# Node tiles in quads instead of triples, and the MLP layers placed anew among the edge batches of a graph network kernel

## The chip, the cores and the metric

The kernel runs on one core of a Trainium2 chip, in one launch. Inputs and outputs lie in the chip's memory. The metric is the device time of one execution in microseconds (us). All values are 32-bit floats, and every matmul runs in that type.

## What is computed

`x` has 6250 rows (nodes) of 256 features. There are 100000 edges, each with 256 features and a receiver `dst`, and the edges come sorted by `dst`. Two blocks follow one another:

```python
aggr = segment_sum(edge_attr, dst, num_segments=6250)
h = relu(concat([layernorm(x), aggr]) @ W1 + b1)
h = relu(h @ W2 + b2)
x = x + h @ W3 + b3
# attention over 64 slices per head, 8 heads
sw = softmax(((layernorm(x) @ W_x + b_x) @ W_slice + b_slice) / temperature)   # per head
token = einsum(fx_mid, sw) / sum(sw)          # fx_mid = layernorm(x) @ W_fx + b_fx
x = x + attention_of_tokens(token) spread back by sw @ W_out + b_out
```

The first block needs the sum over all edges of a node before its first layer can take that node in. The second block needs the new `x`.

## The kernel before

The order of each engine's work is written out by hand, with semaphores between the engines.

**Edge batches.** The edges come in 100 chunks of about 1 MB, two chunks to a batch, so there are 50 batches (0 to 49). SyncE (SP) issues the loads (L426) into a ring of four chunks, two batches. A chunk's slot is loaded again once TensorE (PE) has used the chunk. In a batch PE sums the edges of each group into a window of 32 nodes by matmuls with one-hot weights that VectorE (DVE) makes (L1288). ScalarE (ACT) copies the sums out (L731), PE turns them by transposes (L1318, `turn`), and DVE adds them into `agg` (L1035). `turn` stands at the end of a batch in PE's order.

**Node side.** `x` is cut into 49 tiles of 128 nodes. Sixteen triples of tiles (`X_TILES = 3`) are loaded with batches 0 to 15 (L475). Each triple passes through layernorm (DVE L960, GpSimd (POOL) L609 to L614, ACT L702), PE transposes (L1391), an ACT copy (L707), the part of the first layer that needs no edges (L1400) and an ACT copy (L712) over the next three batches. In `batch` on PE, triple b-3 is in L1400 and triple b-2 in L1391. POOL adds `b3` to each triple right after its layernorm (L619).

**MLP.** From batch 20 on, each batch holds one unit of the MLP, placed by the tables `L1_AT`, `L2_AT` and `L3_AT`: a first layer over 512 nodes (L1323, 8 matmul instructions of 512 columns), a second layer (L1329, likewise) or a third layer over one triple (L1408, 12 instructions of 256 columns, whose stationary operand is read from `hid` with a step of three words). With 11, 10 and 9 units, all of the batches 20 to 49 are taken. A first layer may run once no later edge can reach its nodes. So that this holds for any input, windows are clamped from below, and edges that fall out set a flag. The `far` branch (`pe.If`, L1430, and its like on DVE, ACT and SP) then computes again. With this input it is not taken.

**After the batches** come the rest of the MLP (seven triples and the last tile, from L1490 on), the folding of attention weights (L1472, L1480, L1486), and then `soft_step` over 49 tiles: logits (L1534), softmax on DVE, POOL and ACT, and token sums (L1543). POOL computes the second layernorm's scale in steps (`rstd`, L639 to L645; the power on L643), one of them inside `soft_step` for the last seven tiles, whose statistics DVE takes at the steps in `LATE_AT`. Then the attention over tokens and `project` (L1630), which writes the result by triples.

This is how a third layer reads its operand:

```python
def of_triple(columns, a):
    return columns.rearrange("p (n a) -> p a n", a=X_TILES)[:, a, :]
```

## Time and profile before

| | us |
|---|---|
| median of 3 runs | 617.09 (616.53 to 617.28) |
| the profiled execution, own time | 617.23 |
| its span, first to last instruction | 615.4 |
| PE busy in the span | 588.2 |
| DVE busy | 375.8 |
| ACT busy | 349.7 |
| POOL busy | 227.4 |

The span is 1.83 us shorter than the execution's own time. Busy time of PE is modelled and says little by itself: a matmul that waits in the pipeline counts as busy. In the rows below, a start time less the start time before it is the better measure. The span has three parts: the edge batches up to about 304 us, the rest of the MLP up to about 345 us, and from there the attention block.

### The profile page before, as it was taken

The page shows a single profiled execution, that of the slowest core. Times are in us where ns is not written, and L with a number is a line of the kernel's source. Part 1 is how long each engine was busy: PE and PEld are TensorE (multiplying, and loading weights), DVE is VectorE, ACT ScalarE, POOL GpSimd, SP SyncE. Part 2 cuts the span into 40 slices and gives each one's busy share as a digit, 9 for nine tenths or more (in the row PEclk, how much of TensorE's full clock was granted, in tenths as well). Part 3 has the DMA queues.
Part 4 walks back from the last instruction along what each step waited for, and adds up shares of the span by engine and source line. Part 5 has one row for each costly group of instructions (what it writes and reads, how often), then busy time and mean ns, then how long its engine had stood idle before and what let it go on. Part 6 is the DMA issues. An engine that isn't in the chain of part 4 may idle for free.

```text
span 615.4 us, 11229 instructions
## 1 busy us (share of the span) xinstructions
PE 588.2 (96%) x3335; PEld 344.7 (56%) x3335; DVE 375.8 (61%) x1044; ACT 349.7 (57%) x498; POOL 227.4 (37%) x287
## 2 busy tenths in 40 slices
PE   5799999989999999999899999999999998999998
PEld 2455555545655555454578543433433434888886
DVE  6845545435667656656456899988888886322222
ACT  5245655622121221322125699989999985777773
POOL 4345565600000000000043566676666663695000
PEclk9689999999999999999999999999999999999999
DMA  8999999999999999999204265655556553011112
GB/s 327 404 411 404 418 419 419 391 382 385 391 368 386 365 371 378 354 374 358 63 28 92 44 118 109 112 97 113 109 111 119 111 112 69 27 77 77 77 77 84
DMA packets 101853, 140.47 MB, mean 228 GB/s; under 512 B 82763, under 2 KB 83745, under 8 KB 89141
## 3 DMA queue, kind: packets, MB, share of 16 engines
q1 hardware_dynamic: 101669, 139.72, 66.7%
q8 instruction: 20, 0.33, 0.2%
q10 hardware_dynamic: 144, 0.26, 0.2%
q14 instruction: 20, 0.16, 0.1%
HBM read 114.29 MB, written 6.40 MB: 196 GB/s over the span
## 4 chain that ended last, share of the span: by engine, by line
PE 76%; DMA 16%; DVE 2%; issue 2%; SPq 1%; ACT 1%; POOL 1%; ACTq 0%; DVEq 0%; POOLq 0%
DMA ring_mem<-edges_in 16%; PE ps L1630 14%; PE ps L1288 13%; PE ps L1534 12%; PE ps L1543 11%; PE ps L1408 7%; PE ps L1329 7%; PE ps L1323 7%; PE ps L1318 2%; PE ps L1400 1%; SPq L426 1%; DMA big<-side 1%; ACT ring_mem L786 0%; DVE ring_mem L1164 0%; DVE ring_mem L1166 0%
## 5 line engine op out<-in xcount | busy, mean ns | idle before, releaser
L1035 DVE TENSOR_TENSOR big<-big,ps 128x64 f32 x319 | 70.8, 222 | 97.4 <-PE ps L1318 50.2
L1288 PE MATMUL ps<-ring_mem,side 128*32 128x256 f32 (+1 forms) x1596 | 103.7, 398 | 14.4 <-DMA ring_mem<-edges_in 14.4
L1534 PE MATMUL ps<-side,ring_mem 128*128 128x512 f32 x196 | 93.7, 600 | 2.1 <-ACT ring_mem L786 2.1
L1288 PEld LDWEIGHTS ps<-ring_mem,side 128*32 128x32 f32 (+1 forms) x1596 | 51.8, 113 | 50.1 <-issue 24.9
L1630 PE MATMUL ps<-side,ring_mem 128*128 128x256 f32 x360 | 77.9, 379 | 0.0
L1630 PEld LDWEIGHTS ps<-side,ring_mem 128*128 128x128 f32 x360 | 68.4, 190 | 9.3
L670 POOL TENSOR_TENSOR ring_mem<-ring_mem 128x512 f32<-128x512 f32 x48 | 61.2, 1275 | 28.8 <-DVE ring_mem L1178 28.8
L731 ACT ACTIVATE side<-ps 128x512 f32<-128x512 f32 (+1 forms) x50 | 25.5, 510 | 81.1 <-PE ps L1288 81.1
L866 ACT ACTIVATE ring_mem<-big 128x1024 uint16 (+1 forms) x45 | 60.6, 1358 | 15.6 <-PE ps L1630 15.6
L632 POOL MEMSET ring_mem<- 128x128 f32 x1 | 0.2, 204 | 177.3 <-PE ps L1288 177.3
L1534 PEld LDWEIGHTS ps<-side,ring_mem 128*128 128x128 f32 x196 | 34.2, 189 | 52.8 <-issue 27.3
L663 POOL TENSOR_TENSOR ring_mem<-ring_mem 128x512 f32<-128x512 f32 x49 | 51.5, 1051 | 31.0 <-DVE ring_mem L1166 31.0
L1239 DVE TENSOR_TENSOR x_sb<-ps,x_sb 128x256 f32 (+1 forms) x49 | 20.8, 424 | 64.2 <-PE ps L1630 61.2
L793 ACT ACTIVATE side<-ring_mem 128x1024 uint16<-128x1024 uint16 x49 | 51.7, 1056 | 1.4 <-DVE ring_mem L1176 0.8
L1408 PE MATMUL ps<-first_sb,big 128*128 128x256 f32 x196 | 47.1, 389 | 1.7 <-issue 1.7
L1543 PE MATMUL ps<-ring_mem,xn 128*128 128x512 f32 x100 | 47.5, 598 | 0.1
L1400 PE MATMUL ps<-ln_t,first_sb 128*128 128x384 f32 (+1 forms) x136 | 47.2, 490 | 0.0
L1543 PE MATMUL ps<-ring_mem 128*128 128x512 f32 x96 | 45.7, 598 | 0.6 <-DVE ring_mem L1178 0.6
L1408 PEld LDWEIGHTS ps<-first_sb,big 128*128 128x128 f32 x196 | 42.2, 251 | 6.6 <-issue 6.3
L1323 PE MATMUL ps<-big,side 128*128 128x512 f32 (+1 forms) x104 | 45.2, 579 | 0.0
L1329 PE MATMUL ps<-big,side 128*128 128x512 f32 (+1 forms) x104 | 45.1, 578 | 0.0
L1164 DVE TENSOR_TENSOR ring_mem<-ps,side 128x512 f32<-128x512 f32 x49 | 33.9, 692 | 18.0 <-PE ps L1534 17.6
(144 smaller groups left out, 832.7 us busy)
## 6 DMA issues: line engine op xcount, KB each, us to landing
ring_mem<-edges_in SPq DMA_DIRECT2D x99, 1024.0 KB, 7.4
x_sb<-x_in SPq DMA_DIRECT2D x16, 384.0 KB, 5.7
result<-x_sb SPq DMA_DIRECT2D x16, 384.0 KB
ring_mem<-ring_mem SPq DMA_TRANSPOSE x49, 2.4
big<-side SPq DMA_TRANSPOSE x49, 3.1
side<-later_w_in SPq DMA_DIRECT2D x1, 512.0 KB, 6.8
ring_mem<-edges_in SPq DMA_DIRECT2D x2, 256.0 KB, 4.9
ring_mem<-L_ffn_W_x_in SPq DMA_DIRECT2D x2, 256.0 KB, 3.1
```

What stands on the lines that cost most here:

```text
L670: pool.tensor_tensor(sw_sum, sw_sum, soft[:, (s - 1) % UNROLL, :], ALU.add).then_inc(sw_summed, 1)
L793: act.activation(halves[:, s % 2], words(soft[:, (s - 2) % UNROLL, :]), ACT.Copy).then_inc(split_ready, 1)
L866: act.activation(words(stage[:, s, :]), sw_t[:, bass.ds(t, 1)].rearrange("p t h n -> p (t h) n"), ACT.Copy).then_inc(staged, 1)
L1035: dve.tensor_tensor(win, win, found[:, :, q * WINDOW:(q + 1) * WINDOW], ALU.add).then_inc(groups_added, 1)
L1288: return mm(ps[q * WINDOW:(q + 1) * WINDOW, SUM_BANKS[h], col:col + F], lhsT=hot[0:parts, h * 2 + j, t, :], rhs=ring8[0:parts, h * 2 + j, ...
L1323: last = mm(ps[:, bank + m, 0:n * P], lhsT=w1b_sb[:, k, m * P:(m + 1) * P], rhs=agg[:, k, bass.ds(i * 4 * P, n * P)], start=(k == 0), stop ...
L1329: last = mm(to, lhsT=w2_sb[:, k, m * P:(m + 1) * P], rhs=hid[:, k, bass.ds(i * 4 * P, cols)], start=(k == 0), stop=(k == KF - 1))
L1400: last = mm(ps[:, 6 + m, 0:n * P], lhsT=w1a_sb[:, k, m * P:(m + 1) * P], rhs=ln_t[:, k, 0:n * P], start=(k == 0), stop=(k == KF - 1))
L1408: last = mm(ps[:, bank + a // 2, (a % 2) * F:(a % 2 + 1) * F], lhsT=nodes if n == 1 else of_triple(nodes, a), rhs=w3_sb[:, k, :], start=(k ...
L1534: last = mm(ps[:, s % 2, :], lhsT=xn_t[:, s % 2, k, :], rhs=wc[:, k, :], start=(k == 0), stop=(k == KF - 1))
L1543: last = mm(ps[:, 4 + k, :], lhsT=rows[:, k * P:(k + 1) * P], rhs=soft[:, r, :], start=isinstance(t, int) and t == 3, stop=isinstance(t, i ...
L1630: last = mm(ps[:, s, 0:F], lhsT=rows, rhs=m_blk[:, j, :], start=(j == 0), stop=(j == PAIRS - 1))
```

## The change

- `x` comes in twelve quads of tiles (`X_TILES = 4`) with batches 0 to 11 instead of sixteen triples with batches 0 to 15. Everything in the node pipeline becomes a third wider and runs four times less often. The node pipeline ends with batch 15 instead of 19.
- The MLP starts at batch 16. Batches 17, 19, 21, 23 and 29 hold no MLP unit and no node work. Batches 16, 18 and 20 hold the first units of the three layers. From batch 22 on first and second layers stand where they stood. Third layers go by quads: eight of 16 instructions, instead of nine of 12. Their operand has a step of four words, and so have the outputs of the transposes L1391.
- The third layer of quad 8 and the second layer of chunk 10 are issued ahead of the `far` branch instead of behind it. After the batches three quads follow, quad 8 apart, in place of seven triples.
- The constant that clamps windows for the first unit of the first layer is made apart (`CLAMPED`), since that unit now stands below chunk 40.
- `b3` loses its own buffer: it is loaded into a slot of `xn` once the node pipeline is done with it, at batch 16, and POOL adds it afterwards, in one run over all quads. `later_w` is loaded with batch 12 instead of 3, `third_w` with batch 17 instead of 21.
- POOL's `rstd` runs in five steps (8, 28, 4, 4 and 5 tiles); two are inside `soft_step`, at steps 10 and 20. DVE takes nine tiles' statistics there, instead of seven.
- SP issues the first two transposes of rows (`turn_rows`) ahead of seven small weight loads.
- The result is written by quads.

```diff
-X_TILES = 3
-X_TRIPS = 10
+X_TILES = 4
+X_TRIPS = 8
...
-L1_AT = {20: 0, 22: 1, 26: 2, 30: 3, 33: 4, 36: 5, 39: 6, 41: 7, 44: 8, 46: 9, 49: 10}
-L2_AT = {21: 0, 24: 1, 27: 2, 31: 3, 34: 4, 37: 5, 40: 6, 42: 7, 45: 8, 47: 9}
-L3_AT = {23: 0, 25: 1, 28: 2, 29: 3, 32: 4, 35: 5, 38: 6, 43: 7, 48: 8}
-LATE_AT = (3, 5, 7, 9, 11, 13, 15)
+L1_AT = {16: 0, 22: 1, 26: 2, 30: 3, 33: 4, 36: 5, 39: 6, 41: 7, 44: 8, 46: 9, 49: 10}
+L2_AT = {18: 0, 24: 1, 27: 2, 31: 3, 34: 4, 37: 5, 40: 6, 42: 7, 45: 8, 47: 9}
+L3_AT = {20: 0, 25: 1, 28: 2, 32: 3, 35: 4, 38: 5, 43: 6, 48: 7}
+CLAMPED = 2 * (min(L1_AT) - 1)
+LATE_AT = (3, 5, 7, 9, 11, 13, 15, 17, 19)
...
-        b3_bc = sb("b3_bc", [P, F])[:, :]
+        b3_bc = xn[:, UNROLL - 1, :]
...
-                    sp.dma_start(b3_bc, b3.rearrange("(a n) -> a n", a=1).broadcast_to([P, F])).then_inc(b3_in, 16)
...
-                if isinstance(b, int) and b == 3:
+                if isinstance(b, int) and b == QUADS:
                     sp.dma_start(later_sb, later_w).then_inc(later_in, 16)
+                if isinstance(b, int) and b == QUADS + 4:
+                    sp.wait_ge(ln_tp, QUADS + 1)
+                    sp.dma_start(b3_bc, b3.rearrange("(a n) -> a n", a=1).broadcast_to([P, F])).then_inc(b3_in, 16)
...
+            ln_quad(0, X_TILES)
+            with pool.Fori(1, QUADS) as i:
+                ln_quad(i, X_TILES)
+            ln_quad(QUADS, 1)
             pool.wait_ge(b3_in, 16)
-            with pool.Fori(1, TRIPLES) as i:
-                ln_triple(i, X_TILES)
-                add_b3(i - 1, X_TILES)
...
+            pool.wait_ge(xn1_ready, TILES)
+            with pool.Fori(0, QUADS) as i:
+                add_b3(i, X_TILES)
...
-            rstd(0, 0, FIRST, FIRST)
+            pool.wait_ge(h1e_added, 2 * (L1_TILES + 1) + 1)
+            rstd(0, 0, FIRST_TILES, X_TILES * FAR_L3)
             pool.wait_ge(fold_t, 1)
             pool.memset(wqkv, 0.0).then_inc(late_clear, 1)
-            for i in range(L3_TRIPLES + 1, TRIPLES - 2):
-                rstd(i - L3_TRIPLES, i * X_TILES, X_TILES, i * X_TILES + X_TILES)
+            rstd(1, FIRST_TILES, X_TILES * FAR_L3 - FIRST_TILES, X_TILES * FAR_L3)
+            rstd(2, X_TILES * FAR_L3, X_TILES, X_TILES * FAR_L3 + X_TILES)
...
+                if isinstance(t, int) and t == LATE_AT[X_TILES - 1] + 1:
+                    rstd(RSTD_STEPS - 2, LATE_TILE, X_TILES, LATE_TILE + X_TILES)
                 if isinstance(t, int) and t == LATE_AT[-1] + 1:
-                    rstd(RSTD_STEPS - 1, LATE_TILE, TILES - LATE_TILE, TILES)
+                    rstd(RSTD_STEPS - 1, LATE_TILE + X_TILES, X_TILES + 1, TILES)
...
             run_batches(pe, batch)
+            pe.wait_ge(h2_ready, 2 * L2_TILES + H2_CREDIT)
+            pe.wait_ge(x2_ready, L3_QUADS)
+            full_layer3(L3_QUADS, 4)
+            layer2(MLP_CHUNKS - 2, 4 * P, [ps[:, m, :] for m in range(KF)])
 
             def far_chunk(c, steps, parts, loads):
...
             full_layer3(i + 1, 4)
             fold_transposes()
-            pe.wait_ge(h1e_added, 2 * MLP_CHUNKS + 1)
-            full_layer3(i + 2, 6)
             pe.wait_ge(h2_ready, 2 * (MLP_CHUNKS - 1) + H2_CREDIT)
             layer2(MLP_CHUNKS - 1, 4 * P, [ps[:, m, :] for m in range(KF)])
-            pe.wait_ge(wx_ready, KF)
-            layer2(MLP_CHUNKS, P, [ps[:, 2, m * P:(m + 1) * P] for m in range(KF)])
+            layer2(MLP_CHUNKS, P, [ps[:, 6, m * P:(m + 1) * P] for m in range(KF)])
+            fold_weights()
             pe.wait_ge(x2_ready, i + 2)
-            full_layer3(i + 3, 4)
+            full_layer3(QUADS - 2, 4)
+            fold_biases()
             pe.wait_ge(h2_ready, 2 * (MLP_CHUNKS + 1) + H2_CREDIT)
-            fold_weights()
-            pe.wait_ge(x2_ready, i + 3)
-            full_layer3(i + 4, 6)
-            fold_biases()
-            pe.wait_ge(x2_ready, i + 4)
-            full_layer3(TRIPLES - 2, 4)
```

## Rows read from the trace of the kernel before

**Rows 1.** Chain that ended last: start, duration (us), what; batches 8 to 10.
```profile
62.30 1.97 PE ps L1288 x32
65.06 9.01 DMA ring_mem<-edges_in
74.20 1.97 PE ps L1288 x32
```
**Rows 2.** Timeline, PE, batch 16 (start, duration in us, engine, line, operation).
```profile
109.86 1.93 PE L1288 MATMUL ps<-ring_mem,side 128*32 128x256 f32 x32 [0.34 <-DMA ring_mem<-edges_in]
111.73 2.85 PE L1400 MATMUL ps<-ln_t,first_sb 128*128 128x384 f32 x8
114.41 0.82 PE L1391 MATMUL ps<-ident,xn 128*128 128x128 f32 x6
115.38 1.93 PE L1288 MATMUL ps<-ring_mem,side 128*32 128x256 f32 x32
```
**Rows 3.** Stretches: length, busy by engine, PEclk, DMA share, GB/s.
```profile
85.00:108.00 23.00, 21.56 (x190) 13.53 (x189) 12.19 (x52) 13.94 (x28) 13.23 (x19) 1.00 1.02 420
112.00:155.00 43.00, 40.36 (x329) 22.91 (x329) 18.50 (x69) 14.48 (x27) 7.19 (x11) 1.00 0.97 384
```
**Rows 4.** Loads of `edges_in`, 105 to 150 us: issue to landing.
```profile
DMA to landing us min/median/max: 5.9/8.5/11.4
```
**Rows 5.** Timeline, PE, batch 20, and batches 22 to 25.
```profile
130.11 1.07 PE L1288 MATMUL ps<-ring_mem,side 128*32 128x256 f32 x16
...
144.13 1.93 PE L1288 MATMUL ps<-ring_mem,side 128*32 128x256 f32 x32
146.00 3.70 PE L1323 MATMUL ps<-big,side 128*128 128x512 f32 x8
149.53 0.60 PE L1318 MATMUL ps<-ident,side 128*128 128x128 f32 x4
150.06 1.93 PE L1288 MATMUL ps<-ring_mem,side 128*32 128x256 f32 x32
...
155.22 1.93 PE L1288 MATMUL ps<-ring_mem,side 128*32 128x256 f32 x32
...
161.15 1.07 PE L1288 MATMUL ps<-ring_mem,side 128*32 128x256 f32 x16
```
**Rows 6.** Timeline, PE, from batch 49 to the softmax loop.
```profile
297.29 3.14 PE L1288 MATMUL ps<-ring_mem,side 112*32 112x256 f32 x28
...
306.23 2.90 PE L1408 MATMUL ps<-first_sb,big 128*128 128x256 f32 x12 [1.73 <-issue]
...
344.74 1.88 PE L1534 MATMUL ps<-side,ring_mem 128*128 128x512 f32 x4
```
**Rows 7.** Timeline around POOL's late `rstd` step, POOL and PE.
```profile
399.38 1.49 POOL L643 TENSOR_TENSOR ring_mem<-ring_mem,half 128x7 f32<-128x7 f32 x1
...
406.16 1.98 PE L1534 MATMUL ps<-side,ring_mem 128*128 128x512 f32 x4 [1.19 <-ACT ring_mem L786]
```
**Rows 8.** Timeline, PE's weight loads of one third layer.
```profile
151.93 2.58 PEld L1408 LDWEIGHTS ps<-first_sb,big 128*128 128x128 f32 x12 [0.41 <-issue]
```
**Rows 9.** Timeline, ACT's copy of window sums in batch 49.
```profile
300.46 0.60 ACT L731 ACTIVATE side<-ps 128x512 f32<-128x512 f32 x1 [5.73 <-PE ps L1288]
```
**Rows 10.** Line L1430 on PE's sequencer: duration ns, start us.
```profile
L1430 PEldq COMPARE_BRANCH  x1: 4938/4938/4938, 301.1 to 301.1; - x1
```
**Rows 11.** POOL's additions of `b3`: count, busy us, mean ns, idle before.
```profile
L619 POOL TENSOR_TENSOR x_sb<-x_sb,b_bc 128x768 f32 (+2 forms) x17 | 30.1, 1772 | 1.6 <-ACT xn L702 1.4
```
**Rows 12.** Weight loads by form: count, busy us, mean ns, idle before.
```profile
L1408 PEld LDWEIGHTS ps<-first_sb,big 128*128 128x128 f32 x196 | 42.2, 251 | 6.6 <-issue 6.3 <-DVE x_sb L977 0.2
L1630 PEld LDWEIGHTS ps<-side 128*128 128x128 f32 x32 | 6.1, 190 | 0.8
L1261 PEld LDWEIGHTS ps<-ident,big 40*128 40x128 f32 x8 | 1.0, 214 | 0.0
```

More of the change, by code:

```diff
@@ L470, in batch @@
                                      ).then_inc(x_tail_in, 16)
-                    sp.dma_start(b3_bc, b3.rearrange("(a n) -> a n", a=1).broadcast_to([P, F])).then_inc(b3_in, 16)
-                if what == "x" and before(b, TRIPLES):
+                if what == "x" and before(b, QUADS):
                     if past(b, 1):
@@ L521, in _ @@
             with sp.If(far > 0):
-                sp.wait_ge(mv2_ready, X_TILES * L3_TRIPLES)
-                for i in range(L3_TRIPLES):
+                sp.wait_ge(mv2_ready, X_TILES * FAR_L3)
+                for i in range(FAR_L3):
                     sp.dma_start(tiles_of(i * X_TILES, X_TILES).rearrange("p t f -> p (t f)"), rows_of(x, i, X_TILES)
@@ L557, in turn_rows @@
                 sp.dma_start_transpose(x_turned[:, b], x_halves[:, b]).then_inc(x_landed[b], 16)
-            for t in range(TURN_AHEAD):
+            turn_rows(0, 0)
+            turn_rows(1, 1)
+            sp.wait_ge(late_clear, 1)
+            for n, w in enumerate((w_q, w_k, w_v)):
+                for hh in range(2):
+                    sp.dma_start(wqkv[hh * D:(hh + 1) * D, n, hh * D:(hh + 1) * D], w).then_inc(late_in, 16)
+            sp.dma_start(wfx_sb, w_fx.rearrange("(k p) n -> p k n", p=P)).then_inc(late_in, 16)
+            for t in range(2, TURN_AHEAD):
                 turn_rows(t, t % 2)
@@ L742, in evacuate @@
                     relu_two(L2_AT[b], 4 * P, [ps[:, bank_of(b) + m, :] for m in range(KF)])
-                if isinstance(b, int) and b == TRIPLES + 3:
+                if isinstance(b, int) and b == QUADS + 3:
                     far_reg.append(act.value_load(far_i[0:1, 0:1], min_val=0, max_val=1))
             run_batches(act, evacuate)
+            relu_two(MLP_CHUNKS - 2, 4 * P, [ps[:, m, :] for m in range(KF)])
             with act.If(far_reg[0] > 0):
@@ L759, in _ @@
                                    bias=b2_sb[:, 1:2]).then_inc(gen_h2, 1)
-            relu_two(MLP_CHUNKS - 2, 4 * P, [ps[:, m, :] for m in range(KF)])
             relu_one(MLP_CHUNKS - 1, 4 * P)
@@ L766, in _ @@
             relu_two(MLP_CHUNKS - 1, 4 * P, [ps[:, m, :] for m in range(KF)])
-            relu_two(MLP_CHUNKS, P, [ps[:, 2, m * P:(m + 1) * P] for m in range(KF)])
+            relu_two(MLP_CHUNKS, P, [ps[:, 6, m * P:(m + 1) * P] for m in range(KF)])
             def normalise(t, s):
@@ L939, in rest_of_table @@
                 dve.wait_ge(prep_v, into_bases(FOURS, FEW, CHUNK_GROUPS, 5, 304))
-                late = rel[:, TWOS:CHUNKS, :]
+                late = rel[:, CLAMPED:CHUNKS, :]
                 dve.wait_ge(prep_v, then(dve.tensor_scalar(below, late, 0.0, 8192.0, ALU.is_lt, ALU.mult)))
@@ L1038, in batch @@
                     far_flag()
-                if what == "x" and before(b, TRIPLES):
+                if what == "x" and before(b, QUADS):
                     dve.wait_ge(x_in, b * 16 + 16)
@@ L1443, in _ @@
                 pe.wait_ge(gen_relu, L1_TILES)
-                with pe.Fori(0, L2_TILES) as i:
+                with pe.Fori(0, FAR_L2) as i:
                     pe.wait_ge(gen_h2, i + 1)
@@ L1448, in _ @@
                     last.then_inc(gen_l2, 1)
-                pe.wait_ge(gen_h2, L2_TILES + 1)
-                for i in range(L3_TRIPLES):
+                pe.wait_ge(gen_h2, FAR_L2 + 1)
+                for i in range(FAR_L3):
                     if i > 0:
@@ L1453, in _ @@
                     third_layer(i, X_TILES, 2).then_inc(gen_l3, 1)
[L1454 to L1465 removed]
+                pe.wait_ge(gen_x2, FAR_L3)
             def fold_transposes():
@@ L1487, in fold_biases @@
                 last.then_inc(fold_t, 1)
-            i = L3_TRIPLES
-            pe.wait_ge(h2_ready, 2 * L2_TILES + H2_CREDIT)
-            pe.wait_ge(x2_ready, i)
-            full_layer3(i, 4)
-            layer2(MLP_CHUNKS - 2, 4 * P, [ps[:, m, :] for m in range(KF)])
+            i = L3_QUADS
             pe.wait_ge(groups_added, CREDIT + ALL_SUMS)
```

167 lines of the change are left out of this document (82 added, 85 removed).

## The prediction

> **What bounds the kernel now.** I read the chain that ended last first, then the starts of TensorE's (PE's) batches in the timeline, because the distance of two starts says more than PE's modelled busy time. In the chain the reader is to see loads of edges alternate with PE's window sums: from 62.30 to 74.20 two batches pass, 5.95 us each, with a 9.01 us load between them [rows 1]. PE alone would need less. From the start of batch 16 to that of batch 17, where nothing is waited for after the sums begin, it takes 5.52 us: 1.87 for the sums (111.73 - 109.86), 2.68 for L1400, 0.97 for six transposes of L1391 and the two of `turn` [rows 2]. So the batches with `x` are bound by the transfers, which run at 420 GB/s [rows 3]: two chunks of 1.05 MB take 5.0 us and a triple 0.94.
>
> Behind them the transfers are slower: 384 GB/s from 112 to 155 us [rows 3], or 5.46 us for two chunks. The first landing after an issue takes at least 5.9 us [rows 4]. A batch that starts when its second chunk lands frees its slots some 2.0 us later (its sums are 1.87); the chunk issued then lands at 7.9, the next 2.5 behind it at 10.4, and that serves the batch after the next. So pairs can't come closer than 5.2 us here, though the bytes need 5.0. The triple of `x` that stood in the queue covered this. From batch 22 on PE is the bound: 5.93 us with a first or second layer (144.13 to 150.06), 5.16 with a third layer over a triple (150.06 to 155.22), and batch 25 starts at 161.15 [rows 5]. Batch 49 starts at 297.29; PE then works until 304.50, stands 1.73 us at the `far` branch, and begins its last logits ahead of the softmax loop at 344.74 [rows 6]. That loop is PE's too, but for short waits around POOL's late `rstd`, one of 1.19 us [rows 7].
>
> **The change part by part.** I sum against the profiled execution's own 617.23 us.
>
> *1. Up to batch 25.* A quad adds a third to L1400: 512 columns as in L1323, whose eight instructions take 149.53 - 146.00 = 3.53 us [rows 5], against 2.68, +0.85; and two transposes of 0.97/8 = 0.12, +0.24. A batch with `x` becomes 5.52 + 1.09 = 6.61 us on PE, over the transfers' 5.0 + 1.25 = 6.25. So PE becomes the bound, in ten batches (4 to 13): 10 x (6.61 - 5.94) = +6.7. In front of them the first four quads bring 0.31 us of bytes more each, +1.25. Batch 14 (last full L1400, transposes of one tile) and 15 (one tile) need about 5.9 and 3.3 instead of 5.94 each, -2.7. Batch 16 then starts at about 109.86 + 5.3 = 115.2. From there the batches hold, in turn, a unit and nothing; a pair needs 5.93 + 2.4 (sums 1.87, `turn` 0.53 [rows 2, 5]) = 8.3 us of PE, and the transfers 10 to 11. So the transfers set the pace for nine pairs of chunks, with no `x` to cover the latency. At 5.46 each [rows 3] that is 49.1, with `third_w` and `b3` 1.0 (0.26 and 0.13 MB at 384 GB/s), less 0.9 since from batch 20 on sums begin with the first chunk (16 instructions at once in batch 20 [rows 5]): batch 25 starts at 164.4 instead of 161.15, **+3.3**. Lower end: 5.0 per pair, 160.3 (-0.9). Upper end: about 6 us for the five pairs issued by batches 15 to 19, 5.2 for the others, 166.1 (+5.0). I take the middle since its row is of the same stretch, and the queue is as shallow as there.
>
> *2. Batches 25 to 49.* Before, sixteen units and eight triples: 16 x 5.93 + 8 x 5.16 = 136.1. After, sixteen units, seven quads and one empty batch. A quad has four instructions more at 2.58/12 = 0.215 us [rows 8], +0.86, and I add 0.05 for the wider step: 6.07. The empty batch needs 1.87 of sums, ACT's copy of 0.60 [rows 9], which nothing covers there, 0.53 of `turn`, and some 0.3 between engines: 3.3. Sum 94.9 + 42.5 + 3.3 = 140.7, **+4.6** (3.8 without the waits in the empty batch; 6 if a load is late for it).
>
> *3. After the batches.* Remaining third layers fall from 22 tiles to 17: 5 x 4 x 0.215 = -4.3. The branch holds PE's sequencer for 4.94 us from 301.1 [rows 10], while PE's queue lasts only to 304.50. Now a quad (16 x 0.215 = 3.4) and a second layer (3.5) stand ahead of it, 6.9 us, which cover it: -1.7. If the sequencer, whose waits for the hidden layer come in between, is no earlier ahead of PE than now, the gap stays: 0. The seven small weight loads moved behind two row transposes on SP delay nobody by more than two issues. Sum **-5.8** with 0.2 for wider steps (-4.1 to -6.0).
>
> *4. Softmax loop.* One late step of seven columns (power 1.49 us) with a wait of 1.19 [rows 7] becomes two, of four and five. If each made the same wait, +1.2; if the shorter ones fit into POOL's pauses, -1.2. DVE's two more tile statistics lie beside PE's matmuls. I take **+0.5**, as the power's time hardly follows its columns.
>
> *5. At no cost.* The additions of `b3` (30.1 us over all triples [rows 11]) leave POOL's pipeline and run after batch 16 in POOL's idle time; the first third layer, in batch 20, comes before the last of them but waits only for its own quad. Uncovered, the first addition of about 2.4 us would be the price. `later_w` (1.25 us) falls into a batch bound by PE. `CLAMPED` is some small operations in the set-up. The last quad's output is issued before the last tile's, as the last triple's was.
>
> *6. Operands with a step of four words.* L1408's loads at step three take 251 ns, against 190 for a contiguous one, but matmuls still come every 0.215 us [rows 8, 12]: the longer load is hidden. A load at step four exists only at L1261, 214 ns with 40 rows [rows 12]. Bounds: nothing, or, if the 61 ns grow with the step (61 x 3/2 = 92) and none of the 31 more is hidden, 16 x 0.031 = 0.5 per quad, for twelve quads 6. I took 0.05 per quad, as the step that is there costs no pace.
>
> The Trainium skill ("SBUF — State Buffer", section "Specifications (TRN2)") states that SBUF is read in lines of 16 bytes, that full rate needs two hits in a line, and that each crossing to a new line costs. By it a step of four words is worse than three. The longer load agrees with it; the unchanged pace doesn't show it. It also states ("PSUM — Partial Sum Buffer", "Specifications (TRN2)") that non-contiguous PSUM patterns slow matmuls significantly; L1391 writes at step three, and eight transposes, six of them such, come in 0.97 us, so the trace speaks against it here.
>
> **Sum.** 3.3 + 4.6 - 5.8 + 0.5 = +2.6, or 619.8 us; the median stands 0.14 below the profiled execution, so **619.7**.
>
> **Rivals.**
> *A, an exchange.* The transfers keep 420 GB/s after the `x` stage, as they do within it. Part 1 is then about 0 instead of +3.3 (161.3): 616.4 to 617.5. For it: 23 us at the full rate. Against it: the latency [rows 4] and the 43 us behind.
> *B, faster.* Each step at its good end: PE has collected a lead in the stage with `x`, loads are never late (-0.9), the empty batch has no wait (3.8), everything after the batches is hidden (-6.0), the late steps fit (0): sum -3.1, 614.0 to 615.5. For it: PE's idle time at the branch is really removed, and 0.4 us in each batch with `x`. Against it: four empty batches return that time.
> *C, slower still, by the loads.* Step four costs 0.5 per quad in full, on top of the forecast, +5.4: 625. It decides as soon as one load takes longer than the 0.215 us that its matmuls come in. For it: the load at step three is 61 ns longer than a contiguous one. Against it: the unchanged pace at step three. (The rule on lines of 16 bytes in the Trainium skill, "SBUF — State Buffer", would have it so.)
> *D, the branch is not covered.* +1.7 on the forecast: 621.4. The sequencer waits for the activations of chunk 10, whose first layer ends only with batch 49.
>
> **How the numbers follow.** A measurement of this kernel can't tell less than some 0.2%, 1.2 us, from no change. Chances: forecast 0.36, A 0.23, B 0.23, C 0.09, D 0.09. Faster by over 1.2: B and a little of A, 0.25. Same: most of A and the forecast's lower edge, 0.25. Slower: 0.50. The range leaves out the half of B below 614.5 and most of C: 614.5 to 623.5. Most of the chance of a loss or gain lies in part 1.
>
> **What would show each step.** Batches 5 to 13 start 6.6 us apart without waits for `edges_in`. Batches 17 to 24 wait for it; batch 25 starts at 164.4 (161 by A, 160 by B). From there to batch 49 it is 140.7. From the end of batch 49 to the logits ahead of the loop it is 34.4 instead of 40.2, with no gap at the branch (D: 36.1). L1408 comes every 0.215 us (C: 0.245). In the loop two waits near tiles 10 and 20 replace the one. I am wrong if transfers hold 5.0 us per pair without `x`, or if the empty batches let them get so far ahead that later stalls, which I don't see, vanish.

## The result, and where the time went

| | before | changed |
|---|---|---|
| median of 4 runs, us | 616.81 (615.5 to 617.28) | 628.66 (626.35 to 629.08) |
| ratio | 1 | 1.0196, 95% interval 1.0174 to 1.0218 |
| profiled execution, own time and span | 617.23, 615.4 | 628.36, 626.0 |

The change makes the kernel about 2% slower (1.7 to 2.2%), 12 us. The forecast was 619.7, 2.6 us slower, with 623.5 as the upper end. The span splits at the same places as in the prediction:

| part of the span, us | before | changed | difference | predicted |
|---|---|---|---|---|
| up to the start of batch 25 | 161.15 | 167.47 | +6.32 | +3.3 |
| batch 25 to batch 49 | 136.14 | 143.95 | +7.81 | +4.6 |
| batch 49 to the last logits ahead of the loop | 47.45 | 43.65 | -3.80 | -5.8 |
| from there to the end | 270.66 | 270.93 | +0.27 | +0.5 |
| sum | 615.4 | 626.0 | +10.6 | +2.6 |

So the first three parts were each about 2 to 3 us worse than forecast. (The changed kernel's lines stand a little lower than the old ones: L1302 for L1288, L1414 for L1400, L1405 for L1391, L1422 for L1408, L1337 and L1343 for L1323 and L1329.)

**The stage with `x` went at the predicted pace.** Timeline of TensorE (PE), the window sums of batches 10 and 11, where the kernel before has 5.95 us per batch [rows 1]:

```profile
78.24 1.93 PE L1302 MATMUL ps<-ring_mem,side 128*32 128x256 f32 x32
84.83 1.93 PE L1302 MATMUL ps<-ring_mem,side 128*32 128x256 f32 x32
```

They are 6.59 us apart (predicted 6.61) and no wait for `edges_in` stands in brackets: PE has become the bound. Batch 16 starts at 115.26 (predicted 115.2), but that is in part luck: two errors cancel. The first four quads, put at +1.25 us, did not delay batch 4 in these two profiles (38.48 us, 38.59 before). And batch 15 took 4.74 us instead of the 3.3 of the forecast, since batch 16 waits 1.50 us for its load.

**Batches 16 to 25 did not.** The same timeline behind it:

```profile
115.26 1.93 PE L1302 MATMUL ps<-ring_mem,side 128*32 128x256 f32 x32 [1.50 <-DMA ring_mem<-edges_in]
...
120.98 1.93 PE L1302 MATMUL ps<-ring_mem,side 128*32 128x256 f32 x32
...
126.75 3.64 PE L1302 MATMUL ps<-ring_mem,side 128*32 128x256 f32 x32 [2.81 <-DMA ring_mem<-edges_in]
130.32 4.74 PE L1343 MATMUL ps<-big,side 128*128 128x512 f32 x8
...
135.21 1.93 PE L1302 MATMUL ps<-ring_mem,side 128*32 128x256 f32 x32
```

Two things show. PE waits 2.81 us for a load of edges ahead of batch 18. Then the same 32 matmuls take 3.64 us instead of 1.93. The view of stretches says why (columns: length, then busy time of PE, PE's weight loads, DVE, ACT and POOL with their instructions, granted clock, DMA share, GB/s):

```profile
115.00:126.00 11.00, 8.09 (x76) 3.98 (x76) 8.53 (x11) 1.71 (x3) 10.25 (x5) 0.98 1.02 398
126.00:133.00 7.00, 6.25 (x36) 2.93 (x37) 5.57 (x7) 0.38 (x1) 7.00 (x4) 0.54 0.86 314
133.00:145.00 12.00, 10.20 (x88) 6.45 (x87) 10.70 (x14) 2.25 (x4) 12.00 (x5) 1.00 0.94 358
```

After PE's idle time in batch 17 its granted clock averages 0.54 from 126 to 133 us: most of that time it is at the lower of its two levels, 1.2 GHz. The transfers run at 314 to 398 GB/s, where [rows 3] have 384. And DVE and POOL are busy nearly throughout, which they are not in the kernel before (18.50 and 7.19 of 43 us [rows 3]). Groups of instructions between 121 and 146 us (POOL's to 147) show the one-hots of DVE and POOL's additions of `b3`:

```profile
L899 DVE TENSOR_TENSOR side<-iota_w,rel 128x256 f32<-128x256 f32 x8 | 17.3, 2203 | 1.5 <-PE ps L1302 1.5
L1051 DVE TENSOR_TENSOR big<-big,ps 128x64 f32 x16 | 3.5, 219 | 1.6
L626 POOL TENSOR_TENSOR x_sb<-x_sb,xn 128x1024 f32 (+1 forms) x11 | 25.6, 2365 | 0.0
```

A one-hot takes 2.2 us, as long as one of POOL's additions beside it, where it takes 0.42 without them (run without_b3). DVE's sums into `agg`, which read one operand from PSUM, keep their 0.22 us.

**A batch with a quad** is 6.36 us long (311.42 - 305.06), not 6.07. Timeline of PE, batch 48:

```profile
305.06 1.93 PE L1302 MATMUL ps<-ring_mem,side 112*32 112x256 f32 x32
306.93 4.13 PE L1422 MATMUL ps<-first_sb,big 128*128 128x256 f32 x16
310.89 0.60 PE L1332 MATMUL ps<-ident,side 128*128 128x128 f32 x4
311.42 3.14 PE L1302 MATMUL ps<-ring_mem,side 112*32 112x256 f32 x28
```

and the loads of its stationary operand, from the page (251 ns for a step of three in [rows 12]):

```profile
L1422 PEld LDWEIGHTS ps<-first_sb,big 128*128 128x128 f32 x196 | 46.8, 327 | 4.2 <-issue 4.0
```

**The empty batch 29** takes 3.23 us, as predicted (3.3), but batch 31, two later, takes 7.16 instead of 5.93:

```profile
192.05 1.93 PE L1302 MATMUL ps<-ring_mem,side 128*32 128x256 f32 x32
195.28 2.01 PE L1302 MATMUL ps<-ring_mem,side 128*32 128x256 f32 x32
...
201.29 1.93 PE L1302 MATMUL ps<-ring_mem,side 128*32 128x256 f32 x32
204.41 3.67 PE L1343 MATMUL ps<-big,side 128*128 128x512 f32 x8 [1.18 <-ACT big L729]
...
208.45 1.93 PE L1302 MATMUL ps<-ring_mem,side 128*32 128x256 f32 x32
```

Two batches' sums and a quad's statistics reach DVE in the time of one and a half. Its addition of batch 30's first layer comes late, ACT's relu behind it, and the second layer waits 1.18 us.

**After the batches** the cover of the branch works. Where the kernel before has a gap of 1.73 us [rows 6], the quad follows the last transposes at once, in the timeline of PE:

```profile
318.02 0.60 PE L1332 MATMUL ps<-ident,side 128*128 128x128 f32 x4
318.46 4.02 PE L1422 MATMUL ps<-first_sb,big 128*128 128x256 f32 x16
322.32 3.60 PE L1343 MATMUL ps<-big,side 128*128 128x512 f32 x8
...
355.07 1.98 PE L1541 MATMUL ps<-side,ring_mem 128*128 128x512 f32 x4 [1.21 <-ACT ring_mem L796]
```

The last row is new: the logits of tile 2 wait 1.21 us. Timeline of SyncE (SP), which issues the transposes of rows (L556) that they need:

```profile
341.40 2.62 SPq L556 DMA_TRANSPOSE ring_mem<-ring_mem  x2
344.06 1.23 SPq L563 DMA_DIRECT2D ring_mem<-L_ffn_W_q_in  x2
345.34 1.24 SPq L563 DMA_DIRECT2D ring_mem<-L_ffn_W_k_in  x2
346.62 1.23 SPq L563 DMA_DIRECT2D ring_mem<-L_ffn_W_v_in  x2
347.89 0.59 SPq L564 DMA_DIRECT2D ring_mem<-L_ffn_W_fx_in  x1
348.60 10.92 SPq L556 DMA_TRANSPOSE ring_mem<-ring_mem  x4
```

The seven small loads stand between the second and the third transposition and hold SP for 4.5 us.

### The profile page after: what moved, and what is told of

The parts are those of the page before. It is cut to its first block, busy times and chain, and to the rows that moved or that the text cites. A ratio compares the mean times of both kernels' runs of the same rounds, so it can differ in the third digit from the quotient of the medians.

```text
span 626.0 us, 10926 instructions
## 1 busy us (share of the span) xinstructions
PE 594.1 (95%) x3303; PEld 340.4 (54%) x3303; DVE 389.0 (62%) x1035; ACT 347.6 (56%) x486; POOL 222.7 (36%) x264
## 4 chain that ended last, share of the span: by engine, by line
PE 74%; DMA 14%; DVE 4%; SPq 2%; ACT 2%; issue 2%; POOL 1%; DVEq 0%; ACTq 0%; POOLq 0%
PE ps L1636 14%; DMA ring_mem<-edges_in 13%; PE ps L1302 12%; PE ps L1541 11%; PE ps L1550 10%; PE ps L1343 6%; PE ps L1422 6%; PE ps L1337 5%; PE ps L1414 5%; PE ps L1332 2%; PE ps L1405 1%; DMA big<-side 1%; DVE ring_mem L1179 1%; DVE ring_mem L1181 1%; DVE ring_mem L1193 1%
## 5 line engine op out<-in xcount | busy, mean ns | idle before, releaser
L1302 PE MATMUL ps<-ring_mem,side 128*32 128x256 f32 (+1 forms) x1596 | 105.6, 402 | 14.9 <-DMA ring_mem<-edges_in 14.7
L1302 PEld LDWEIGHTS ps<-ring_mem,side 128*32 128x32 f32 (+1 forms) x1596 | 49.6, 114 | 54.2 <-issue 22.8
L899 DVE TENSOR_TENSOR side<-iota_w,rel 128x256 f32<-128x256 f32 x100 | 54.5, 586 | 5.7 <-PE ps L1302 4.7
L1422 PE MATMUL ps<-first_sb,big 128*128 128x256 f32 x196 | 50.0, 407 | 0.0
L1422 PEld LDWEIGHTS ps<-first_sb,big 128*128 128x128 f32 x196 | 46.8, 327 | 4.2 <-issue 4.0
L1343 PE MATMUL ps<-big,side 128*128 128x512 f32 (+1 forms) x104 | 46.1, 588 | 1.2 <-ACT big L729 1.2
L1414 PE MATMUL ps<-ln_t,first_sb 128*128 128x512 f32 (+1 forms) x104 | 45.6, 581 | 0.0
L1337 PE MATMUL ps<-big,side 128*128 128x512 f32 (+1 forms) x104 | 45.2, 579 | 0.0
```

The source lines that it names most:

```text
L899: dve.tensor_tensor(hot[:, b], iota_w[:, :].unsqueeze(1).broadcast_to(shape), where.unsqueeze(2).broadcast_to(shape), ALU.is_equal).then_i ...
L1302: return mm(ps[q * WINDOW:(q + 1) * WINDOW, SUM_BANKS[h], col:col + F], lhsT=hot[0:parts, h * 2 + j, t, :], rhs=ring8[0:parts, h * 2 + j, ...
L1337: last = mm(ps[:, bank + m, 0:n * P], lhsT=w1b_sb[:, k, m * P:(m + 1) * P], rhs=agg[:, k, bass.ds(i * 4 * P, n * P)], start=(k == 0), stop ...
L1343: last = mm(to, lhsT=w2_sb[:, k, m * P:(m + 1) * P], rhs=hid[:, k, bass.ds(i * 4 * P, cols)], start=(k == 0), stop=(k == KF - 1))
L1414: last = mm(ps[:, 6 + m, 0:n * P], lhsT=w1a_sb[:, k, m * P:(m + 1) * P], rhs=ln_t[:, k, 0:n * P], start=(k == 0), stop=(k == KF - 1))
L1422: last = mm(ps[:, bank + a // 2, (a % 2) * F:(a % 2 + 1) * F], lhsT=nodes if n == 1 else of_quad(nodes, a), rhs=w3_sb[:, k, :], start=(k = ...
```

## The experiments

Ratios are to the kernel before, with 95% intervals; the changed kernel has 1.0196. The place of batch 25 is given as its distance from the start of batch 15, both from the timeline, since the first batches differ by up to 2 us from run to run. The changed kernel has 57.0 us there (167.47 - 110.52). In other runs that leave this stretch as it is (step_1, step_mix, loads_first) it is 55.5 to 58.2, so one profile tells this distance only to a bit over 1 us. The prediction had 52.5 (164.4 - 111.9); batch 15 itself came 1.4 us sooner than it said.

**1. The step of the operand.** step_1 and step_mix.

```diff
-  lhsT=nodes if n == 1 else of_quad(nodes, a)
+  lhsT=nodes if n == 1 else nodes[:, a * P:(a + 1) * P]                    # step_1
+  lhsT=... nodes[:, o:o + s * (P - 1) + 1:s]   with s = i % 4 + 1, o = a % s   # step_mix
```

> The changed kernel, but each third layer of a quad reads its operand as plain contiguous columns (it then computes with the wrong rows; the amount of work is the same). Theory 'the wide step slows the weight loads': sixteen loads of a quad fall from 3.83 us to 16 x 0.215 = 3.44, a batch with a quad from 6.36 to about 5.97, and twelve quads give back 12 x 0.39 = 4.7 us: about 624. Rival 'the quad is slow for another reason' (its PSUM banks, its moving operand): the sixteen stay at 3.8 us and the time stays at 628.7 within 1.

> The changed kernel, but the third layers read their operand with a step of one, two, three and four words in turn (quads 0 and 4: one; 1 and 5: two; 2 and 6: three; 3 and 7: four; it then computes with the wrong rows). One profile gives the cost of each step. Theory 'the load is hidden until it is longer than the matmuls come': loads of about 190, 220, 250 and 327 ns, spacing 0.215 us for one, two and three and 0.239 only for four. Rival 'the cost grows evenly with the step': 0.215, 0.223, 0.231 and 0.239.

step_1: 624.67 us, ratio 1.0133 (1.0071 to 1.0195); a batch with a quad takes 5.95 us. The interval overlaps the changed kernel's, so the price rests on the traces here and on the two runs of experiment 9. step_mix, timeline of the weight loads of quads 0 to 3, steps one to four:

```profile
139.51 3.32 PEld L1422 LDWEIGHTS ps<-first_sb,big 128*128 128x128 f32 x16 [0.41 <-issue]
168.00 3.33 PEld L1422 LDWEIGHTS ps<-first_sb,big 128*128 128x128 f32 x16 [0.41 <-issue]
185.82 3.44 PEld L1422 LDWEIGHTS ps<-first_sb,big 128*128 128x128 f32 x16 [0.41 <-issue]
208.25 3.83 PEld L1422 LDWEIGHTS ps<-first_sb,big 128*128 128x128 f32 x16 [0.41 <-issue]
```

Single loads take 190, 196, 252 and 330 ns, and the batches with quads 5.95, 5.96, 6.02 and 6.36 us. So steps one and two cost the same, three 0.07 us per quad and four 0.41; twelve quads at step four lose 4.9. The starts of the single loads in this trace show how: behind the first two of a quad they follow one another every 0.216 us at steps one, two and three, and every 0.235 at step four. Step three loses its little at the first two loads. The theory of step_mix held, then: a load of 252 ns still hides behind the matmuls, one of 330 doesn't, and the cost does not grow evenly with the step. The Trainium skill ("SBUF — State Buffer", section "Specifications (TRN2)") states that SBUF is read in lines of 16 bytes and needs two hits in a line for full rate. The lengths of the four loads agree with it: at a step of two words, two hits per line, a load is hardly longer (196 ns), and at a step of four, one hit, it is the longest (330).

**2. Loads issued earlier.** twos32. With four groups per chunk instead of two from batch 16 on, PE finishes one chunk before it starts the other, so that the first slot comes free by itself.

```diff
-TWOS = 40
+TWOS = 32
...
```

> The changed kernel, but the chunks with two groups end at chunk 32 instead of 40, so that in batches 16 to 19 each chunk's slot comes free by itself, the first one some 1.1 us after the batch starts instead of 2.0. Theory 'the pairs of batches 18 to 21 came 6 to 7 us apart because their loads are issued too late to follow the one before': they come about 5.3 us apart, batch 25 starts 3 to 5 us sooner than 167.5, and the time falls to about 625 (two more transposes in each of four batches, 0.2 us each, lie in idle time). Rival 'the transfers of this stretch are slowed by something else' (vector engines, the small loads): spacing and batch 25 unchanged within 1 us, time 628 to 629.

629.2 us, 1.0222 (1.0176 to 1.0268): no gain. But the load of batch 25 landed at 163.34 instead of 167.71, at 416 to 423 GB/s between 116 and 141 us. The first half of the theory held, then; PE did not profit, as its timeline shows:

```profile
135.33 1.07 PE L1302 MATMUL ps<-ring_mem,side 128*32 128x256 f32 x16 [0.89 <-DVE side L899]
...
149.99 3.67 PE L1337 MATMUL ps<-big,side 128*128 128x512 f32 x8 [1.85 <-issue]
...
158.42 0.66 PE L1332 MATMUL ps<-ident,side 128*128 128x128 f32 x4 [2.46 <-ACT side L741]
```

The first row waits for a one-hot beside POOL's additions. The other two come after the last addition (145.5 us) and wait for DVE, whose work has piled up: the first layer takes in DVE's sums, and ACT's copy stands behind a relu that waits for DVE's addition. Without the additions (twos32_without_b3, below) no wait for ACT or DVE up to batch 25 is longer than 0.94 us.

**3. The additions of `b3`.** without_b3 leaves them out of the changed kernel, twos32_without_b3 out of twos32.

```diff
-            with pool.Fori(0, QUADS) as i:
-                add_b3(i, X_TILES)
-            add_b3(QUADS, 1)
+            pool.memset(row_no[:, :], 0.0).then_inc(xb3_ready, QUADS + 1)
```

> The changed kernel without the additions of b3 (it leaves b3 out; POOL only signals). While they run (121 to 147 us, 2.36 us each), DVE's one-hots (L899) take 2.2 us instead of 0.42. Theory 'the blocked DVE is on the path': one-hots of about 0.42 us, batch 25 starts 2 us or more before 167.5, and the time is 626 or less. Rival 'PE waits for the transfers at the same time anyway': one-hots fall to 0.42 us, but batch 25 and the time stay within 1 us of 167.5 and 628.7.

> The kernel of the run twos32 (slots freed singly from batch 16 on) without the additions of b3 (it leaves b3 out). In twos32 the pair of batch 25 landed at 163.3 instead of 167.7, but the batch started at 166.6, after waits for one-hots and for DVE's sums. Theory 'the gain of the earlier transfers was lost to the blocked DVE': no such waits, batch 25 starts at 163 to 164.5 and the time is about 625.5. Rival 'TensorE's low clock took it': waits for DVE vanish, but stretches at half clock remain and batch 25 stays after 165.5.

without_b3: 627.48 us, 1.0197 (1.0169 to 1.0224). Batch 25 comes at 54.7 us in its profile, but the runs show no gain; late loads and the low clock remain (0.66 from 126 to 131 us). The one-hots are short again:

```profile
L897 DVE TENSOR_TENSOR side<-iota_w,rel 128x256 f32<-128x256 f32 x8 | 3.0, 421 | 7.5 <-PE ps L1300 7.5
```

twos32_without_b3: 623.78 us, 1.0133 (1.0109 to 1.0158), batch 25 at 52.4. Stretches of PE:

```profile
121.00:126.00 5.00, 2.75 (x44) 1.00 1.01 424
126.00:131.00 5.00, 5.00 (x36) 1.00 1.01 415
131.00:136.00 5.00, 3.31 (x52) 1.00 1.01 405
136.00:141.00 5.00, 4.98 (x33) 1.00 1.01 418
```

Transfers are at full rate and the clock stays up (1.00). So each of the two causes hides the other: removed alone, neither gives anything that the runs can tell; together they give 0.6%, some 4 us. This run leaves `b3` out altogether; what complete kernels gain stands under 7 and 9.

**4. The clock.** hold_clock and hold_clock_half put idle matmuls into empty batches.

```diff
+                if isinstance(b, int) and b in (17, 19, 21, 23):
+                    if b == 17:
+                        pe.wait_ge(h1x_ready, 2 * (QUADS + 1))
+                    keep_busy(4, 4, bank_of(b))        # hold_clock_half: keep_busy(2, 4, bank_of(b))
                 turn(b, h, groups)
```

> The changed kernel with 1.8 us of idle matmuls in the empty batches 17, 19, 21 and 23, so that TensorE is not idle there while it waits. Theory 'the low clock of 126 to 133 us is a cost of its own': batch 18's sums fall from 3.64 to 1.87 us and its second layer from 4.7 to 3.5, batch 25 starts 2 us sooner and the time is about 626.5. Rival 'the transfers set the pace, and the slow sums only use up waiting time': granted clock 1.0 there, but batch 25 and the time within 1 us of 167.5 and 628.7.

> The run hold_clock with half of its idle matmuls: there they took 3.7 us in each empty batch instead of the 1.8 that I had reckoned, which bound the batches by themselves. Now about 1.85 us in batches 17, 19, 21 and 23. Theory 'the low clock is a cost of its own': no stretch at half clock after batch 17, batch 25 at 165.5 or before, time about 626.5. Rival 'the transfers set the pace': batch 25 and the time within 1 us of 167.5 and 628.7, whatever the clock.

hold_clock: 634.31 us, 1.029 (1.0228 to 1.0351). My dose was wrong, the matmuls took 3.7 us and bound the batches by themselves. hold_clock_half: 629.06 us, 1.0205 (1.0178 to 1.0233). Its stretches:

```profile
116.00:121.00 5.00, 2.93 (x28) 0.50 0.90 367
121.00:126.00 5.00, 5.00 (x22) 0.84 0.65 236
126.00:131.00 5.00, 5.00 (x59) 1.00 0.85 328
131.00:136.00 5.00, 5.00 (x38) 1.00 0.90 357
```

Behind batch 17 the clock stays at 1.00, and still batch 25 is at 58.5 us and the time as it was. But of these 58.5 us batch 15 took 7.5, where it took 4.7 in the changed kernel, and the clock had already fallen in batch 16, both ahead of the first idle matmuls. So this run tells only that a full clock from 126 us on gains nothing that the time shows. What the low clock of the changed kernel costs apart from the waits that lead to it stays open.

**5. The branch alone.** before_branch: the kernel before, with the third layer 9 and the second layer 10 moved ahead of the branch on PE, ACT and DVE.

```diff
             run_batches(pe, batch)
+            pe.wait_ge(h2_ready, 2 * L2_TILES + H2_CREDIT)
+            pe.wait_ge(x2_ready, L3_TRIPLES)
+            full_layer3(L3_TRIPLES, 4)
+            layer2(MLP_CHUNKS - 2, 4 * P, [ps[:, m, :] for m in range(KF)])
```

> The kernel before, with one part of the change alone: third layer 9 and second layer 10 stand ahead of the far branch, triples and tables as they were. Theory 'they cover the branch': no gap of 1.73 us, 1.5 to 1.7 us faster than before (ratio 0.9973). Rival 'the sequencer reaches the branch that much later, and the gap only moves': a gap of 1 us or more behind the second layer, ratio 0.999 to 1.001.

614.41 us, 0.9974 (0.9954 to 0.9993), and in PE's timeline no gap:

```profile
303.71 0.60 PE L1320 MATMUL ps<-ident,side 128*128 128x128 f32 x4
304.15 2.82 PE L1410 MATMUL ps<-first_sb,big 128*128 128x256 f32 x12
```

This part of the change is a gain of 1.6 us (0.4 to 2.8), as forecast.

**6. The small loads.** loads_first puts the seven loads ahead of `turn_rows(0, 0)` again.

```diff
-            turn_rows(0, 0)
-            turn_rows(1, 1)
             sp.wait_ge(late_clear, 1)
...
-            for t in range(2, TURN_AHEAD):
+            for t in range(TURN_AHEAD):
```

> The changed kernel, but SP issues the seven small weight loads ahead of all transposes of rows again, as the kernel before does. In the changed kernel the third transposition is issued at 348.6 us, behind the loads (344.1 to 348.5), and the logits of tile 2 then wait 1.21 us for ACT. Theory 'the moved loads delay the softmax loop': the third transposition follows the second directly, no wait ahead of the loop, 1.2 us less (627.4). Rival 'the wait only moves to the next tile, or the loads now delay the first transposition': the loop starts no earlier, time within 0.5 of 628.7.

627.49 us, 1.0192 (1.0161 to 1.0223). In the timeline the wait is gone:

```profile
349.67 3.90 PE L1420 MATMUL ps<-first_sb,big 128*128 128x256 f32 x16
353.40 1.88 PE L1539 MATMUL ps<-side,ring_mem 128*128 128x512 f32 x4
```

From batch 49 (310.74) to these logits it is 42.66 us instead of 43.65, 1.0 less. The runs are too far apart to tell that from none.

**7. Other places for `b3`.** spread_b3 adds each quad's `b3` just ahead of its third layer; b3_early and b3_early_twos32 put the additions back into POOL's node pipeline.

```diff
+            for i, b in enumerate((0, 22, 26, 30, 33, 36, 41, 44, 46, 47, 48, 49)):   # spread_b3
+                pool.wait_ge(win_psum, 2 * b + 1)
+                add_b3(i, X_TILES)
...
+        b3_early = side[:, 1024:1280]                       # b3_early: later_w lands there later
...
-                if isinstance(b, int) and b == QUADS:
+                if isinstance(b, int) and b == QUADS + 3:
+                    sp.wait_ge(xb3_ready, QUADS + 1)
                     sp.dma_start(later_sb, later_w).then_inc(later_in, 16)
...
```

> The kernel of the run twos32, complete, with the additions of b3 spread over the batches: the first quad's at once, each other one just ahead of its third layer. Theory 'the run of additions between 121 and 147 us is what cost': as without b3, batch 25 at 162 to 163.5 and a ratio of about 1.0135 to the kernel before, since a single addition of 2.4 us finds DVE idle where PE sets the pace. Rival 'each addition costs wherever it stands': one-hots late at each third layer, a quad's batch longer than 6.36 us, ratio 1.02.

> The changed kernel with the additions of b3 back in POOL's node pipeline, each right behind its quad's layernorm, as before the change (b3 lies in the space of later_w, which is therefore loaded with batch 15 instead of 12; still complete). Theory 'b3 alone is not what costs, the late issue of loads sets the pace as well': one-hots at 0.42 us behind batch 16, but a ratio within 0.002 of the changed kernel's 1.0196, as without b3 (1.0197). Rival 'the move of b3 is the loss of that stretch': batch 25 at 163 or before, ratio 1.013 or less. A batch with x stays at 6.6 us by both.

> The run b3_early with slots freed singly from batch 16 on, as in twos32 (complete). Theory 'late issue and blocked one-hots cost together, and each hides the other': batch 25 at 162 to 163.5, a ratio of 1.0125 to 1.0145, as in twos32_without_b3 (1.0133). Rival 'the additions cost as much wherever they stand': batches with x longer than 6.6 us, or a ratio of 1.018 and more.

spread_b3: 631.04 us, 1.0245 (1.0214 to 1.0275), no better than twos32 (1.0222). Batch 25 came at 55.2, but batch 31, behind the empty batch, took 11.5 us: there an addition (194.48 us) held a one-hot for 2.59 us when DVE was latest. Theory and rival both missed: batches with a quad stayed at 6.36 us. b3_early: 629.14 us, 1.0206 (1.0187 to 1.0225), as forecast. b3_early_twos32: 626.86 us, 1.018 (1.0157 to 1.0203), the rival's number, and no gain that the runs can tell; but the rival's reason fails, since batches with `x` stayed at 6.59 us. Both move the load of `later_w`, SP waits for POOL ahead of it, and between 106 and 111 us only about 230 GB/s are moved; batch 16's load lands 2 us late. These two runs mix two effects.

**8. The places of the units.** dense_20 puts the first three units back at batches 20, 21 and 23; dense_all adds twos32, loads_first and b3_early to it.

```diff
-L1_AT = {16: 0, 22: 1, ...
-L2_AT = {18: 0, 24: 1, ...
-L3_AT = {20: 0, 25: 1, ...
+L1_AT = {20: 0, 22: 1, ...
+L2_AT = {21: 0, 24: 1, ...
+L3_AT = {23: 0, 25: 1, ...
...
```

> The changed kernel with the first units of the three layers back at batches 20, 21 and 23, so that batches 16 to 19 hold no unit and only batch 29 is empty behind them. Theory 'the transfers set the pace up to batch 25, wherever the units stand': batches 16 to 19 take 5.3 to 6 us each, the others 6, and batch 25 starts within 1.5 us of 167.5, ratio 1.018 to 1.022. Rival 'the empty batches between units are what costs' (low clock, loads issued late): batch 25 at 165 or before, ratio 1.016 or less.

> The changed kernel with all four repairs: units as in dense_20, b3 as in b3_early, slots freed singly as in twos32, small weight loads first as in loads_first (complete). What is left of the change is the quads, with their step of four, and the cover of the branch. Theory 'quads cost 4.7 us by their step, gain 1.6 at the branch, and the rest is neutral': ratio 1.005 to 1.010. Rival 'a stage of x bound by TensorE can't be won back, whatever stands behind it': ratio 1.013 or more.

dense_20: 631.56 us, 1.0253 (1.0233 to 1.0272), batch 25 at 61.0. dense_all: 630.96 us, 1.0248 (1.0227 to 1.0268), batch 25 at 57.9. For dense_20 both theories missed: I had held the places to be neutral, or the empty batches to be harmful. With four empty batches in a row PE waits for loads up to batch 20 and then has a unit in each of the batches 20 to 24, which take 5.93 to 7.90 us. So the change's alternation of unit and empty batch is the better way, by 3.5 us, to place the MLP behind quads. In dense_all the rival held by its number, but not by its reason: repaired_step_one, below, has the same stage of `x` and comes to 1.0071.

**9. All repairs.** repaired is complete: twos32, loads_first, and `b3` in POOL's node pipeline, kept in columns of `h1x` that the last quad fills, so that no load moves. repaired_step_one adds step_1.

```diff
+        b3_early = tmp[:, 11904:12160]
...
+                    if isinstance(b, int) and b == QUADS + 2:
+                        act.wait_ge(xb3_ready, QUADS + 1)
...
```

> The changed kernel, complete, with three repairs: slots freed singly from batch 16 on (twos32), b3 added in POOL's node pipeline again (it lies in the columns of the last quad in h1x until those are written, so that no load of weights moves, which cost b3_early 2 us), and the small weight loads first (loads_first). Theory 'late issue and blocked one-hots are the loss of batches 16 to 25, and they show only when both go': batch 16 at 113 to 115, batch 25 at 162 to 163.5, ratio 1.0133 - 0.0016 = 1.0117, within 0.002. Rival 'the additions cost as much in the stage of x': batches with x over 6.6 us or batch 25 after 165, ratio 1.017 and more.

> The run repaired, with the third layers of quads reading contiguous columns as in step_1 (it then computes with the wrong rows). Theory 'the causes add up': 4.9 us less than repaired, a ratio of about 1.004, the rest being the empty batches, less the covered branch. Rival 'with earlier starts the loads of edges bind again behind batch 25': ratio 1.008 or more.

repaired: 625.93 us, 1.016 (1.0124 to 1.0196), batch 25 at 51.3 us; the clock is 1.00 from 111 us on. repaired_step_one: 620.42 us, 1.0071 (1.0049 to 1.0093), batch 25 at 52.2. The stretch is repaired as far as forecast (the batch behind it, 7.75 instead of 6.36 us, gives 1.4 back), but the ratios are 0.003 to 0.004, some 2 to 3 us, above what I expected. By the times repaired can't be told from the changed kernel (1.0174 to 1.0218): that the two causes go in a complete kernel is shown by its trace, not by its time. The 5.5 us between the two runs agree with 4.9 for the step, and their intervals lie apart.

**10. The kernel before, improved.** before_both is before_branch with TWOS = 32; both_rows gives each tile 128 consecutive rows of `x`, so that a triple's operands are contiguous too.

```diff
-            return v[bass.ds(i * X_NODES, n * P), :].rearrange("(p t) f -> p (t f)", p=P)
+            return v[bass.ds(i * X_NODES, n * P), :].rearrange("(t p) f -> p t f", p=P)
...
-            return columns.rearrange("p (n a) -> p a n", a=X_TILES)[:, a, :]
+            return columns[:, a * P:(a + 1) * P]
```

> The kernel before with its branch covered, as in the run before_branch (ratio 0.9974), and with slots freed singly from batch 16 on, as in twos32. In the kernel before POOL is done with b3 by batch 18, and batches 20 and 21 take 7 us each, waiting for loads that were issued late. Theory 'late issue makes late loads': batches 20 and 21 take about 6 us, some 2 us less, ratio 0.994. Rival 'the extra transposes and additions of four batches cost as much as the loads gain': ratio 0.997 or more.

> As before_both, and the 128 nodes of a tile are consecutive rows of x instead of every third, so that all operands and outputs of a triple are contiguous; a row of 1 KB is then the largest piece of the transfers of x and of the result. Theory 'step three costs 0.07 us per triple, as in the mixed run (3.44 against 3.32 per sixteen loads, so 0.09 per twelve)': sixteen triples, 1.4 us less than before_both. Rival 'transfers in pieces of 1 KB are slower': the batches with x, bound by the transfers, take longer than 5.94 us, and the time is that of before_both or above.

before_both: 614.08 us, 0.9969 (0.9953 to 0.9984), the fastest version here, 1.9 us below the kernel before. The theory held by half: batch 21 falls from 6.96 to 5.93 us, batch 20 still takes 7.36, and batch 25 starts at 159.66 instead of 161.15. The ratio is the rival's (0.997), and the runs can't tell it from before_branch. both_rows: 615.14 us, 0.9992 (0.9974 to 1.001): a batch with a triple falls from 5.15 to 5.09, but the batches with `x` rise from 5.94 to 6.1, since transfers in pieces of 1 KB are slower (407 GB/s from 45 to 104 us, 416 in before_both). The rival held.

## Why the prediction was wrong

The sign and the order of the parts were right; the size was not. Part by part, by its own steps:

*Part 1, batches up to 25, +3.3.* The pace up to batch 14 held (6.59 us per batch); the start of batch 16 at 115.26 is that pace and the two errors that cancel. "At 5.46 each" for nine pairs failed: from the landing of batch 16's load at 115.13 to that of batch 25's at 167.71 a pair took 5.84, in all 52.6 us where the sum had 50.1 with `third_w` and `b3`. The loads of batches 18 to 21 landed 6.1 to 7.0 us apart. The mechanism, slots that come free too late to keep the transfers going, is shown by twos32 (423 GB/s once a slot comes free by itself). What I left out is that two other things grow in the same stretch: PE idles, and its clock falls (0.54 from 126 to 133 us), so that slow sums free their slots later still (batch 18's at 130.4 us); and DVE is blocked. repaired, which shows none of the three, needs 51.3 us for the distance that I gave 52.5. By the times (twos32_without_b3, 0.6%) some 4 us lie here; how they divide among the three isn't settled: late slots and POOL's additions, each taken away alone, showed nothing, and the clock could not be held by itself.

*Part 5, "at no cost".* This step failed for `b3`. I priced POOL's additions by POOL's idle time, and asked who waits for POOL, but not whom POOL stops. Each holds up a one-hot of DVE for up to its own length. The Trainium skill ("SBUF — State Buffer", section "Who interferes with whom") states just this: a DVE instruction with two inputs in SBUF contends with a GpSimd instruction that reads SBUF, and the later of the two blocks until the other is done; one with at most one SBUF input doesn't. The trace agrees on both sides: the one-hots (two inputs in SBUF) go from 0.42 to 2.2 us, the sums into `agg` (one from PSUM) stay at 0.22.

*Parts 2 and 6, the quads, +4.6 in all.* Two terms failed. The step of four words, "I take 0.05 per quad", cost 0.41 against a contiguous operand and 0.34 against step three; the bound of 0.5 was there, as rival C with a chance of 0.09, and the truth was near that end, if not by its sum: the load is 79 ns longer than at step three, not 31, and only about 0.02 us of a load shows in the pace. My reason for the low end was that step three costs no pace. That was right, but it said nothing of a longer load. A batch with a quad takes 0.29 us more than the 6.07 that I had reckoned, seven of them 2.0. The empty batch was right in itself (3.23), but it moves DVE's work together, and batch 31 gives 1.2 us back.

*Part 3, after the batches, -5.8.* It came at -3.8. The branch is covered (-1.7, shown twice). "Delay nobody by more than two issues" failed: I counted who stands behind the seven loads on SP, but not that the third transposition is needed within 5 us. That is 1.21 us by the timeline and 1.0 by that of loads_first, though the times don't tell it from none. The four quads here pay their step too, about 1.4 us, where the sum had 0.2.

*Part 4, the loop, +0.5,* came at +0.27, but not by its steps. Of the two waits near tiles 10 and 20 only the second came (1.20 us at 431.22), as long as the one that it replaces; near the first no wait is longer than 0.21. And "the power's time hardly follows its columns" was a wrong reading: in the kernel before it takes 0.85 us for 3 columns, 1.49 for 7 and 5.11 for 30.

What is left over: with the step, `b3`, the late slots and the small loads taken out (repaired_step_one) the kernel is still 0.7% slower than before, some 2 us more than these causes leave; the uncertainties of the runs add up to about as much. Its profiled execution, the shortest of its eleven (618.63), splits into +6.3 us up to batch 15, -5.0 to batch 25, +5.4 to batch 49, -5.8 to the logits and +0.2 behind: even then the quads pay in the stage with `x` and later what the stretch between gives. The echo of the empty batch is in the +5.4 (batches 30 and 31 take 7.02 and 6.52 us, 1.7 more than two batches of 5.93). Where the 2 us lie isn't settled.

## What to carry to other kernels

Ask of an operation that is moved into an engine's idle time not only what waits for it, but what it stops: here additions of GpSimd, put beside VectorE's work on two operands in SBUF, stretched that work from 0.42 to 2.2 us. Where two causes each keep the same work late, taking one away shows nothing; try them together before calling either harmless. And that a cost is hidden at one size does not say that it is at the next: a load of 252 ns was hidden behind the matmuls, one of 330 was not.

## What the runs showed that I had not expected

- Weight loads at steps of one, two, three and four words take 190, 196, 252 and 330 ns, and follow one another every 0.216 us up to step three, every 0.235 at step four.
- DVE's one-hots slow fivefold (0.42 to 2.2 us) beside POOL's additions, its sums from PSUM not at all.
- PE's granted clock fell to its lower level during a wait of 2.81 us in a stretch in which every second batch was short (0.50 from 126 to 131 us), and the next sums took 3.64 us instead of 1.93.
- The rate of the transfers hangs on when a slot comes free: 314 to 398 GB/s in batches 16 to 21 of the changed kernel, and 416 to 423 between 116 and 141 us once the first slot of a pair was loaded again 1.1 us after the batch's start instead of 2.0 (twos32).
